# Four pipelined stages whose rounds were looped on every engine, now written out with constant addresses and counts

## Chip, core and metric

The kernel runs on one core of a Trainium2 chip. The metric is the device time in microseconds (us) of one execution. Each engine (TensorE, VectorE, ScalarE, GpSimd, SyncE) has its own instruction stream, and they meet in semaphores. In rows of the profile PE is a matmul of TensorE and PEld its weight load, DVE is VectorE, ACT ScalarE, POOL GpSimd and SP SyncE; a name with q behind it is that engine's sequencer, which handles branches, register work, waits and DMA issues.

## What is computed

Two decoder layers with gated cross attention over B = 32 sequences of L = 128 tokens, D = 128, and a context of S = 120 tokens each, in float32:

```
x = x + tanh(g_xattn[0]) * L0_xattn(layernorm(x), ctx, ctx, mask, bias, ...)  # 16 heads of 8, additive bias, mask
x = x + tanh(g_ffn[0])   * L0_ffn(layernorm(x), w_up, w_down)                 # ternary weights, rms, gelu, 512 wide
x = x + tanh(g_xattn[1]) * L1_xattn(layernorm(x), ctx, Wq, Wk, Wv, Wo)        # 16 heads of 64, no bias
x = x + tanh(g_ffn[1])   * L1_ffn(layernorm(x), w_gate, b_gate, W1, b1, ...)  # 8 experts, the best one for each token
```

The attention bias has the shape (32, 16, 128, 120), 31 MB, and is the largest input. In the last line each token goes to the expert with the highest gate value, and the expert's output is scaled by that softmax probability.

## The kernel before

The work falls into four stages, one behind the other, and each is a software pipeline over rounds. A round takes one sequence (stages 0, 1, 2) or one block of 128 sorted rows (stage 3), and each engine does in round `it` what its place in the pipeline asks for: TensorE may make the scores of `it`, transpose the probabilities of `it - 1` and project `it + 1`.

- Stage 0, `attn0`, 32 sequences. For each four groups of four heads: TensorE makes mask plus scores (L690, L696), VectorE adds the bias and takes the maximum (L1329, L1332), GpSimd subtracts it (L527), ScalarE takes the exponential (L1061), TensorE transposes (L707), ScalarE copies (L1055), TensorE multiplies with the values (L719, L722). VectorE also takes the statistics of the sequence three rounds ahead (L1305), which waits for its x, and of the finished rows (L1290).
- Stage 1, `ffn0`, 32 sequences: up projection (L781), gelu, transposes, down projection.
- Stage 2, `attn1`, 32 sequences: projections in three passes (L846 to L848), scores (L822), VectorE's maxima and differences (L1503, L1506), exponential, GpSimd's scaling (L555), transposes (L841), values (L876), output (L900). Routing of the finished sequence runs beside it, and GpSimd scatters two sequences' rows to DRAM with two indirect DMAs in every second round (L613). VectorE's L1284 normalises a sequence four rounds ahead.
- Stage 3, `expert`, 39 blocks: each takes its rows, the weights of the block's expert, whose number every engine that needs it reads from `block_e` with `value_load`, and stores its rows with an indirect DMA.

The order on each engine is the order of the code: nothing schedules it. What drives the rounds are three helpers. `staged` (stages 0 and 1) writes out the first rounds up to 3 with Python integers, loops over pairs of rounds, and writes out the last; `staged_quads` (stage 2) and `staged_slots` (stage 3) loop over four rounds. With n = 32 and `ahead=3` stage 0 loops rounds 4 to 27; stage 1, with `ahead=1`, rounds 4 to 29; stage 2 rounds 8 to 27; stage 3 rounds 4 to 35 of 39. In a loop the round's number is a register, so an address that depends on it and the count that a wait asks for are computed with register instructions (`REGISTER_ALU`, and `ISA` in the order below); in a written-out round both are constants. SyncE, which issues the loads, has loops of its own: over pairs in stage 0 (`load_seq`, L384), over pairs of context loads in stage 2 (L409) and over four blocks in stage 3.

`load_seq(it)` issues the context of `it + 1`, the mask of `it`, four bias pieces of `it`, each behind the wait that its buffer is free, which is VectorE's bias add of round `it - 2`, and then x of `it + 2` (L339). The x buffer itself is always free. So x of a sequence is issued right behind the last bias add of the round before the one in which VectorE wants it.

Of the kernel before, what the change touches and what calls it, by code (L numbers as in the profile page):

```python
# [38 lines left out]
def live(k, n):  # L39

    return not isinstance(k, int) or 0 <= k < n
# [6 lines left out]

def staged(eng, n, body, ahead=1):

    end = (n - ahead) // 2
    for it in range(max(-ahead, -2), 4):
        body(it, it // 2, it % 2)
    with eng.Fori(2, end) as pair:
        body(pair * 2, pair, 0)
        body(pair * 2 + 1, pair, 1)
    for it in range(end * 2, n + 2):
        body(it, it // 2, it % 2)  # L60


def staged_quads(eng, n, body, ahead, behind):

    first, last = -(-behind // 4), (n - ahead) // 4
    for it in range(-ahead, 4 * first):
        body(it, it // 4, it % 4)
    with eng.Fori(first, last) as turn:
        for k in range(4):
            body(turn * 4 + k, turn, k)  # L70
    for it in range(4 * last, n + behind):
        body(it, it // 4, it % 4)


def staged_slots(eng, n, body):

    for it in range(-1, 4):
        body(it, it // 4, it % 4)
    turns = (n - 1) // 4
    with eng.Fori(1, turns) as turn:  # L80
        for k in range(4):
            body(turn * 4 + k, turn, k)
    for it in range(4 * turns, n + 2):
        body(it, it // 4, it % 4)


def build(nc, x, ctx_in, bias, mask, g_xattn, g_ffn, Wq0, bq0, Wk0, bk0, Wv0, bv0, Wo0, bo0, w_up, w_down,
          Wq1, Wk1, Wv1, Wo1, w_gate, b_gate, W1, b1, W2, b2, out):
    B, L, D = x.shape
# [15 lines left out]
    BLOCKS = NT // 128 + E - 1  # L105
# [5 lines left out]
    with stack:  # L111
# [223 lines left out]
        def _(sp):  # L335
# [47 lines left out]
            sp.dma_start(sorted_rows[SPARE:SPARE + 128, :], blank[:]).then_inc(blanked, 16)  # L383
            with sp.Fori(1, B // 2 - 1) as pair:  # L384
                load_seq(pair * 2, 0)
                load_seq(pair * 2 + 1, 1)
# [13 lines left out]
            def load_ctx(it, par):  # L400

                at_least(sp, c["xcT_pe"], it - 1)
                sp.dma_start(ctx_tok[:, par, :], ctx_in[bass.ds(it, 1), :, :].rearrange("o s d -> (o s) d")).then_inc(ctx1_in[par], 16)
# [4 lines left out]

            with sp.Fori(1, B // 2) as pair:  # L409
                load_ctx(pair * 2, 0)  # L410
                load_ctx(pair * 2 + 1, 1)
# [14 lines left out]
            def load_rows(it, use, slot):  # L426

                if live(it, BLOCKS):

                    at = sp.value_load(block_row[0:1, bass.ds(it, 1)], min_val=0, max_val=SPARE)  # L430
                    at_least(sp, ex["xT_pe"], it - 3)
                    sp.dma_start(rows_n[:, slot, :], sorted_rows[bass.ds(at, 128), 0:D]
                                 ).then_inc(rows_in[slot], 16)
                late, late_slot = it - 2, (slot + 2) % 4
                if live(late, BLOCKS):

                    at = sp.value_load(block_row[0:1, bass.ds(late, 1)], min_val=0, max_val=SPARE)
                    at_least(sp, rows_out[late_slot], (use + (slot - 2) // 4) * 16)
                    sp.dma_start(rows_x[:, late_slot, :], sorted_rows[bass.ds(at, 128), D:REC]
                                 ).then_inc(x_in[late_slot], 16)  # L440

            for it in range(8):
                load_rows(it, it // 4, it % 4)
            with sp.Fori(2, BLOCKS // 4) as turn:
                for k in range(4):
                    load_rows(turn * 4 + k, turn, k)
            for it in range(BLOCKS // 4 * 4, BLOCKS + 2):
                load_rows(it, it // 4, it % 4)
# [3 lines left out]
        def _(pool):  # L452
# [108 lines left out]
            add_bo(0)  # L561
            staged(pool, B, attn0, ahead=3)

            powers_of_var(f, 1, True)

            def ffn_rms(it, half, par):
# [6 lines left out]
                if isinstance(it, int) and it == PART_STEP + 1:  # L573
                    powers_of_var(c, 0, False)

            staged(pool, B, ffn_rms)
            powers_of_var(c, 1, False)

# [53 lines left out]

            pool.wait_ge(ro["tables"], 16)
            staged_quads(pool, B, attn1, ahead=4, behind=5)


# [15 lines left out]

            staged_slots(pool, BLOCKS, store_rows)
            for n in range(4):
# [4 lines left out]
        def _(pe):  # L659
# [109 lines left out]
            pe.wait_ge(bo_set, 1)  # L769
            staged(pe, B, attn0, ahead=3)  # L770

# [28 lines left out]

            staged(pe, B, ffn0)

# [178 lines left out]
            pe.wait_ge(before_set, 1)  # L981
            staged_quads(pe, B, attn1, ahead=4, behind=5)

# [37 lines left out]
            pe.wait_ge(ro["blocks"], 1)  # L1021
            staged_slots(pe, BLOCKS, expert)


        @block.scalar
        def _(act):
# [69 lines left out]

            staged(act, B, attn0, ahead=3)

# [16 lines left out]

            staged(act, B, ffn0)

# [85 lines left out]

            staged_quads(act, B, attn1, ahead=4, behind=5)

# [13 lines left out]

            staged_slots(act, BLOCKS, expert)  # L1220


        @block.vector
        def _(dve):
# [182 lines left out]

            staged(dve, B, attn0, ahead=3)

# [30 lines left out]
            normalise_all(0, 0, f, "xT_pe")  # L1440
            staged(dve, B, ffn0)

# [122 lines left out]
            dve.wait_ge(gate_in, 32)  # L1565
            staged_quads(dve, B, attn1, ahead=4, behind=5)

# [54 lines left out]
            dve.wait_ge(late_in, 16 * 4)  # L1622
            staged_slots(dve, BLOCKS, expert)

# [22 lines left out]
```

## Time and profile before

| | us |
|---|---|
| median of three runs | 988.97 (982.7 to 989.96) |
| the profiled execution | 990.14 |
| its span, first to last instruction | 988.4 |
| PE busy | 852.4 (86%) |
| DVE busy | 736.9 (75%) |
| ACT busy | 539.0 (55%) |
| POOL busy | 478.3 (48%) |

The mean granted TensorE clock is 0.958 of full speed. Stage 0 fills 38 to 313 us of the span, stage 1 327 to 404, stage 2 about 417 to 849, stage 3 864 to the end. A row of busy time by stretch gives the stretch, its length, for PE, PEld, DVE, ACT and POOL in this order (or the one that is named) the busy time and in brackets the number of instructions, then the granted clock, the share of time in which DMA engines were busy, and GB/s.

### The profile page before, as it was taken

The page shows a single profiled execution, that of the slowest core. Times are in us where ns is not written, and L with a number is a line of the kernel's source. Part 1 is how long each engine was busy: PE and PEld are TensorE (multiplying, and loading weights), DVE is VectorE, ACT ScalarE, POOL GpSimd, SP SyncE. Part 2 cuts the span into 40 slices and gives each one's busy share as a digit, 9 for nine tenths or more (in the row PEclk, how much of TensorE's full clock was granted, in tenths as well). Part 3 has the DMA queues.
Part 4 walks back from the last instruction along what each step waited for, and adds up shares of the span by engine and source line. Part 5 has one row for each costly group of instructions (what it writes and reads, how often), then busy time and mean ns, then how long its engine had stood idle before and what let it go on. Part 6 is the DMA issues. An engine that isn't in the chain of part 4 may idle for free.

```text
span 988.4 us, 28737 instructions
## 1 busy us (share of the span) xinstructions
PE 852.4 (86%) x8588; PEld 675.6 (68%) x8589; DVE 736.9 (75%) x1938; ACT 539.0 (55%) x1159; POOL 478.3 (48%) x753
## 2 busy tenths in 40 slices
PE   0687888888887799599999999999999997299995
PEld 0365565556565477489998989898999986156663
DVE  3698999989997577568888888888888885244442
ACT  1265666656665455267666666676666664023321
POOL 2466666676667222314354555554544554223443
PEclk9899999999999799899999999999999998589998
DMA  6455555554554200000000000000000002222221
GB/s 175 111 137 128 134 133 140 133 142 125 137 138 145 70 0 0 6 8 7 7 17 17 18 16 16 16 16 13 16 16 16 12 12 96 71 62 66 70 66 26
DMA packets 107044, 62.59 MB, mean 63 GB/s; under 512 B 77529, under 2 KB 102620, under 8 KB 106864
## 3 DMA queue, kind: packets, MB, share of 16 engines
q1 hardware_dynamic: 103488, 55.59, 22.2%
q0 software_dynamic: 2784, 6.33, 1.9%
q8 instruction: 29, 0.48, 0.2%
q14 instruction: 23, 0.19, 0.1%
q10 hardware_dynamic: 720, 0.00, 0.0%
HBM read 54.38 MB, written 7.97 MB: 63 GB/s over the span
## 4 chain that ended last, share of the span: by engine, by line
PE 46%; issue 22%; POOL 13%; DVE 12%; DMA 2%; ACT 2%; SPq 2%; DVEq 1%; POOLq 1%; ACTq 0%
PE bank L876 6%; PE bank L846 5%; POOL b_t L527 4%; PE bank L998 4%; PE bank L848 4%; PE bank L847 4%; PE bank L1009 3%; DVE mx L1503 3%; PE bank L822 3%; PE bank L841 3%; PE bank L781 3%; PE bank L900 3%; PE bank L790 2%; POOL rstd L500 2%; DVE b_t L1506 1%
## 5 line engine op out<-in xcount | busy, mean ns | idle before, releaser
L555 POOL TENSOR_TENSOR b_t<-b_t,rden 128x480 f32<-128x480 f32 x128 | 125.2, 991 | 205.5 <-DVE rden L1301 205.3
L527 POOL TENSOR_TENSOR b_t<-b_t,mx 128x480 f32<-128x480 f32 x128 | 126.2, 987 | 87.9 <-DVE mx L1332 87.5
L1128 ACT COPY prT<-bank 120x512 f32<-120x512 f32 x128 | 68.9, 590 | 100.7 <-PE bank L841 100.7
L1061 ACT ACTIVATE b_t<-b_t 128x480 f32<-128x480 f32 x128 | 77.6, 606 | 67.0 <-POOL b_t L527 66.7
L1506 DVE TENSOR_TENSOR b_t<-bank,mx 128x480 f32<-128x480 f32 x128 | 84.2, 658 | 12.8
L1329 DVE TENSOR_TENSOR b_t<-bank,w_t 128x480 f32<-128x480 f32 x128 | 83.4, 652 | 13.4 <-PE bank L696 13.1
L1055 ACT COPY prT<-bank 120x512 f32<-120x512 f32 x128 | 71.3, 583 | 31.5 <-PE bank L707 31.5
L846 PE MATMUL bank<-xcT_hi,w_hi 128*128 128x256 f32 (+1 forms) x256 | 80.0, 313 | 8.1 <-DVE r_lg L1535 2.9
L1332 DVE TENSOR_REDUCE mx<-b_t 128x4 f32<-128x480 f32 x128 | 83.6, 653 | 4.4
L1503 DVE TENSOR_REDUCE mx<-bank 128x4 f32<-128x480 f32 x128 | 83.1, 649 | 3.4 <-PE bank L822 3.4
L1296 DVE TENSOR_REDUCE den<-b_t 128x4 f32<-128x480 f32 x128 | 81.6, 637 | 0.5 <-ACT b_t L1134 0.5
L1134 ACT ACTIVATE b_t<-b_t 128x480 f32<-128x480 f32 x128 | 77.6, 609 | 1.8 <-DVE b_t L1506 1.4
L707 PEld LDWEIGHTS bank<-ident,b_t 128*120 128x120 f32 x512 | 56.7, 139 | 23.8 <-ACT b_t L1061 21.1
L847 PE MATMUL bank<-xcT_lo,w_hi 128*128 128x256 f32 (+1 forms) x256 | 72.6, 284 | 0.0
L848 PE MATMUL bank<-xcT_hi,w_lo 128*128 128x256 f32 (+1 forms) x256 | 72.3, 282 | 0.0
L841 PE MATMUL bank<-ident,b_t 128*120 128x128 f32 x512 | 69.3, 278 | 2.2 <-POOL b_t L555 2.1
L707 PE MATMUL bank<-ident,b_t 128*120 128x128 f32 x512 | 69.0, 278 | 0.0
L822 PE MATMUL bank<-k,proj_t 64*128 64x120 f32 x1024 | 65.6, 278 | 1.2 <-DVE o1T L1554 0.8
L876 PE MATMUL bank<-prT,work 120*64 120x128 f32 x1024 | 64.7, 280 | 2.1 <-ACT prT L1128 2.1
L900 PE MATMUL bank<-wo,o1T 128*128 128x128 f32 x512 | 64.2, 280 | 0.6 <-DVE o1T L1554 0.6
L822 PEld LDWEIGHTS bank<-k,proj_t 64*128 64x128 f32 x1024 | 59.7, 188 | 6.9 <-issue 6.9
L1607 DVE TENSOR_TENSOR work<-bank,b_t 128x512 f32<-128x512 f32 x39 | 27.0, 692 | 48.3 <-PE bank L998 48.3
(229 smaller groups left out, 2147.4 us busy)
## 6 DMA issues: line engine op xcount, KB each, us to landing
w_t<-in_fside_Bx16xSxS SPq DMA_DIRECT2D x128, 240.0 KB, 2.8
ctx_tok<-in_ctx SPq DMA_DIRECT2D x64, 60.0 KB, 2.0
work<-sorted_rows SPq DMA_DIRECT2D x39, 65.0 KB, 1.8
work<-sorted_rows SPq DMA_DIRECT2D x39, 64.0 KB, 1.8
xs<-in_x SPq DMA_DIRECT2D x32, 64.0 KB, 2.3
w_t<-in_L_ffn_W SPq DMA_DIRECT2D x1, 2048.0 KB, 8.6
b_t<-in_L_ffn_b SPq DMA_DIRECT2D x1, 2048.0 KB, 7.6
mask_i<-in_mask_Bx1xSxS_ik SPq DMA_DIRECT2D x32, 60.0 KB, 2.0
```

The costliest lines, as they stand in the source:

```text
L527: pool.tensor_tensor(s, s, mx[:, par, HB * j:HB * j + HB].unsqueeze(2).to_broadcast([L, HB, S]), ALU.subtract).then_inc(a["shifted"], 1)
L555: pool.tensor_tensor(p, p, rden[:, par, HB * j:HB * j + HB].unsqueeze(2).to_broadcast([L, HB, S]), ALU.mult).then_inc(s["normed"], 1)
L707: mm = pe.transpose(bank[4 + j % 2][0:S, n * L:n * L + L], sc[:, npar, HB * j + n, :], ident[:])
L822: mm = pe.matmul(bank[2 * g + r][:, n * S:n * S + S], q1[rows, here, n_, par, :], k1[rows, here, n_, par, :], start=(n == 0), stop=(n == H ...
L841: mm = pe.transpose(b_[0:S, n * L:n * L + L], sc[:, npar, HB * j + n, :], ident[:])
L846: pe.matmul(b_, hi_l, hi_r, start=first_, stop=False, skip_group_check=True)
L847: pe.matmul(b_, hi_l, lo_r, start=False, stop=False, skip_group_check=True)
L848: return pe.matmul(b_, lo_l, hi_r, start=False, stop=last, skip_group_check=True)
L876: mm = pe.matmul(bank[g][64 * r:64 * r + 64, n * L:n * L + L], v1[:, npar, HD1 * head:HD1 * head + HD1], prT[:, HB * (2 * g + r) + n, :], ...
L900: mm = pe.matmul(bank[7][:, 0:D], o1T[:, n, :], wo1[:, n, :], start=(n == 0), stop=(n == C1 - 1))
L1503: dve.reduce_max(m, s, AX_X).then_inc(c["max"], 1)
L1506: dve.tensor_tensor(sc[:, par, HB * j:HB * j + HB, :], s, m.unsqueeze(2).to_broadcast([L, HB, S]), ALU.subtract).then_inc(c["shifted"], 1)
```

## The change

The three helpers lose their loops, and with them the argument that names the engine: each calls the body with Python integers from the first round to the last. The load queue's loops in stages 0, 2 and 3 go the same way. No arithmetic, no DMA, no buffer and no semaphore is changed. Lines behind the helpers have numbers lower by 20 to 25.

```diff
-def staged(eng, n, body, ahead=1):
-
-
-
-    end = (n - ahead) // 2
-    for it in range(max(-ahead, -2), 4):
+def staged(n, body, ahead=1):
+
+    for it in range(max(-ahead, -2), n + 2):
         body(it, it // 2, it % 2)
-    with eng.Fori(2, end) as pair:
-        body(pair * 2, pair, 0)
-        body(pair * 2 + 1, pair, 1)
-    for it in range(end * 2, n + 2):
-        body(it, it // 2, it % 2)
-
-
-def staged_quads(eng, n, body, ahead, behind):
+def staged_quads(n, body, ahead, behind):
 
-    first, last = -(-behind // 4), (n - ahead) // 4
-    for it in range(-ahead, 4 * first):
+    for it in range(-ahead, n + behind):
         body(it, it // 4, it % 4)
-    with eng.Fori(first, last) as turn:
-        for k in range(4):
-            body(turn * 4 + k, turn, k)
-    for it in range(4 * last, n + behind):
-        body(it, it // 4, it % 4)
-
-
-def staged_slots(eng, n, body):
-
-    for it in range(-1, 4):
-        body(it, it // 4, it % 4)
-    turns = (n - 1) // 4
-    with eng.Fori(1, turns) as turn:
-        for k in range(4):
-            body(turn * 4 + k, turn, k)
-    for it in range(4 * turns, n + 2):
+def staged_slots(n, body):
+
+    for it in range(-1, n + 2):
         body(it, it // 4, it % 4)
...
-            with sp.Fori(1, B // 2 - 1) as pair:
+            for pair in range(1, B // 2 - 1):
                 load_seq(pair * 2, 0)
                 load_seq(pair * 2 + 1, 1)
...
-            with sp.Fori(1, B // 2) as pair:
+            for pair in range(1, B // 2):
                 load_ctx(pair * 2, 0)
                 load_ctx(pair * 2 + 1, 1)
...
-            for it in range(8):
-                load_rows(it, it // 4, it % 4)
-            with sp.Fori(2, BLOCKS // 4) as turn:
-                for k in range(4):
-                    load_rows(turn * 4 + k, turn, k)
-            for it in range(BLOCKS // 4 * 4, BLOCKS + 2):
+            for it in range(BLOCKS + 2):
                 load_rows(it, it // 4, it % 4)
...
-            staged(dve, B, attn0, ahead=3)
+            staged(B, attn0, ahead=3)
```

VectorE in stage 0, before: the end of the loop's second round, the back edge, and what follows when the loop is left. `b_t` is the buffer of scores, `xs` holds x, `a_...` are stage 0's semaphores.

```order
L1352 RECIPROCAL rden<-bank 128x128 [waits a_pv_pe]
L1355 TENSOR_TENSOR o0T<-bank,rden 128x128 [waits a_y_pe,a_rden]
L1359 ISA [waits a_bo,a_y_pe]
L1359 TENSOR_TENSOR xs<-bank,xs 128x128
L1290 ISA [waits a_x]
L1290 BN_STATS stats_all<-xs 128x6
L56 REGISTER_ALU
L56 COMPARE_AND_BRANCH
L1329 TENSOR_TENSOR b_t<-bank,w_t 128x480 [waits a_s_pe,a_t_pe,bias_in00]
L1332 TENSOR_REDUCE mx<-b_t 128x4 [waits a_biased]
L1305 BN_STATS stats<-xs 128x6 [waits x0_in1]
```

The same place in the changed kernel, where one round meets the next:

```order
L1327 RECIPROCAL rden<-bank 128x128 [waits a_pv_pe]
L1330 TENSOR_TENSOR o0T<-bank,rden 128x128 [waits a_y_pe,a_rden]
L1334 TENSOR_TENSOR xs<-bank,xs 128x128 [waits a_bo,a_y_pe]
L1265 BN_STATS stats_all<-xs 128x6 [waits a_x]
L1304 TENSOR_TENSOR b_t<-bank,w_t 128x480 [waits a_s_pe,a_t_pe,bias_in10]
L1307 TENSOR_REDUCE mx<-b_t 128x4 [waits a_biased]
L1280 BN_STATS stats<-xs 128x6 [waits x0_in0]
```

The branch with its addition is gone, and each wait that had an instruction of its own (`ISA`) to compute its count or its address is now part of the instruction that it guards.

The load queue in stage 0, before: the second half of the loop over pairs (context, mask, bias pieces, x).

```order
L357 ISA [waits a_biased]
L357 DMA w_t<-in_fside_Bx16xSxS_0 128x4x120
L36 REGISTER_ALU
L357 ISA [waits a_biased]
L357 DMA w_t<-in_fside_Bx16xSxS_0 128x4x120
L36 REGISTER_ALU
L357 ISA [waits a_biased]
L357 DMA w_t<-in_fside_Bx16xSxS_0 128x4x120
L339 ISA [waits a_ln]
L339 DMA xs<-in_x 128x128
L384 REGISTER_ALU
L384 COMPARE_AND_BRANCH
```

The same piece in the changed kernel, one whole sequence:

```order
L325 DMA ctx_tok<-in_ctx 120x128 [waits a_xcT_pe]
L333 DMA mask_i<-in_mask_Bx1xSxS_ik 128x120 [waits a_mask]
L337 DMA w_t<-in_fside_Bx16xSxS_0 128x4x120 [waits a_biased] x4
L319 DMA xs<-in_x 128x128 [waits a_ln]
L325 DMA ctx_tok<-in_ctx 120x128 [waits a_xcT_pe]
```

Between the issues no instruction for registers is left; the DMAs and their order are the same.

## Rows read from the trace of the kernel before

**Rows 1.** Busy time by stretch, stage 0: written out, looped, written out

```profile
55.40:72.20 16.80, 14.65 (x205) 9.98 (x205) 15.95 (x34) 10.73 (x24) 11.85 (x16) 1.00 0.57 140
72.20:83.60 11.40, 8.81 (x103) 5.47 (x104) 8.11 (x17) 5.37 (x12) 5.99 (x8) 0.85 0.48 116
92.50:212.94 120.44, 103.06 (x1431) 70.39 (x1429) 111.99 (x238) 75.81 (x168) 83.39 (x112) 1.00 0.56 136
212.94:222.85 9.91, 8.44 (x101) 4.85 (x100) 8.02 (x17) 5.47 (x12) 5.95 (x8) 0.83 0.51 126
282.91:291.33 8.42, 7.35 (x104) 5.00 (x103) 7.98 (x17) 5.37 (x12) 5.92 (x8) 1.00 0.57 142
```

**Rows 2.** Timeline of VectorE, stage 0: a back edge, and between written-out rounds

```profile
109.74 0.66 DVE L1329 TENSOR_TENSOR b_t<-bank,w_t 128x480 f32<-128x480 f32 x1 [0.45 <-PE bank L696]
...
63.84 0.66 DVE L1329 TENSOR_TENSOR b_t<-bank,w_t 128x480 f32<-128x480 f32 x1 [0.17 <-PE bank L696]
```

**Rows 3.** Busy time by stretch, stage 2: written out, first looped round, nineteen more

```profile
471.44:509.33 37.89, 37.85 (x399) 34.91 (x398) 32.06 (x91) 25.91 (x56) 17.46 (x30) 1.00 0.04 14
522.01:536.94 14.93, 12.88 (x134) 11.77 (x133) 12.78 (x29) 9.03 (x19) 7.35 (x11) 1.00 0.07 23
536.94:780.87 243.93, 241.05 (x2518) 220.58 (x2517) 205.48 (x582) 165.78 (x353) 118.86 (x210) 1.00 0.04 15
```

**Rows 4.** L781 alone (stage 1), then L998 alone (stage 3), by stretch

```profile
332.76:337.37 4.61, 2.15 (x4) 1.00 0.02 4
337.37:398.27 60.90, 26.61 (x52) 1.00 0.00 0
...
873.10:875.82 2.72, 1.02 (x2) 1.00 0.24 49
875.82:966.25 90.43, 35.85 (x64) 1.00 0.29 68
```

**Rows 5.** Timeline, stage 2: VectorE L1284 and GpSimd L613, in two rounds

```profile
497.91 0.34 DVE L1284 TENSOR_SCALAR xn<-xs,mean_all,scale_all 128x128 f32<-128x128 f32 x1
...
497.94 0.98 POOL L613 DMA_INDIRECT sorted_rows<-stage,place  x1 [0.30 <-issue]
...
523.38 2.51 DVE L1284 TENSOR_SCALAR xn<-xs,mean_all,scale_all 128x128 f32 x1
...
522.86 0.97 POOL L613 DMA_INDIRECT sorted_rows<-stage,place  x1 [0.30 <-issue]
```

**Rows 6.** Issue to landing of x, loads of 98-300, 70.2 and 80.2 us

```profile
DMA to landing us min/median/max: 2.2/2.3/2.5
...
69.73 0.37 SPq L357 DMA_DIRECT2D w_t<-in_fside_Bx16xSxS  x1
70.33 0.36 SPq L339 DMA_DIRECT2D xs<-in_x  x1
...
DMA to landing us min/median/max: 4.5/4.5/4.5
...
DMA to landing us min/median/max: 3.5/3.5/3.5
```

**Rows 7.** Code loads on q8 in 70.5-71.0 and in 80.3-80.6 us

```profile
q8 instruction: 1, 0.02, 24.4%
...
q8 instruction: 1, 0.02, 25.6%
```

**Rows 8.** Timeline of the round that starts at 72.2: who waited

```profile
74.94 0.29 DVE L1305 BATCH_NORM_STATS2 stats<-xs 128x6 f32 x1 [1.37 <-DMA xs<-in_x]
...
79.12 0.30 PE L762 MATMUL bank<-ident,xn 128*128 128x128 f32 x1 [2.59 <-ACT prT L1055]
```

**Rows 9.** DMA queues in 50-88, 87.1-282.9 (all rows), 282.9-313 and 430-570.5 us

```profile
q8 instruction: 4, 0.07, 1.0%
...
q1 hardware_dynamic: 57473, 26.58, 55.5%
...
q8 instruction: 4, 0.07, 0.9%
...
q8 instruction: 12, 0.20, 0.6%
```

More of the change, by code:

```diff
@@ L561, in _ @@
             add_bo(0)
-            staged(pool, B, attn0, ahead=3)
+            staged(B, attn0, ahead=3)
             powers_of_var(f, 1, True)
@@ L574, in ffn_rms @@
                     powers_of_var(c, 0, False)
-            staged(pool, B, ffn_rms)
+            staged(B, ffn_rms)
             powers_of_var(c, 1, False)
@@ L633, in _ @@
             pool.wait_ge(ro["tables"], 16)
-            staged_quads(pool, B, attn1, ahead=4, behind=5)
+            staged_quads(B, attn1, ahead=4, behind=5)
             out_rows = out.rearrange("b l d -> (b l) d")
@@ L651, in store_rows @@
                                             ).then_inc(rows_out[oslot], 16)
-            staged_slots(pool, BLOCKS, store_rows)
+            staged_slots(BLOCKS, store_rows)
             for n in range(4):
@@ L769, in _ @@
             pe.wait_ge(bo_set, 1)
-            staged(pe, B, attn0, ahead=3)
+            staged(B, attn0, ahead=3)
             pe.wait_ge(a["x"], B)
@@ L799, in ffn0 @@
                     mm.then_inc(f["t_pe"], 1)
-            staged(pe, B, ffn0)
+            staged(B, ffn0)
             def attn1(it, turn, slot):
@@ L981, in _ @@
             pe.wait_ge(before_set, 1)
-            staged_quads(pe, B, attn1, ahead=4, behind=5)
+            staged_quads(B, attn1, ahead=4, behind=5)
             pe.wait_ge(ro["seen"], B)
@@ L1021, in _ @@
             pe.wait_ge(ro["blocks"], 1)
-            staged_slots(pe, BLOCKS, expert)
+            staged_slots(BLOCKS, expert)
         @block.scalar
@@ L1095, in attn0 @@
                     exponent(3)
-            staged(act, B, attn0, ahead=3)
+            staged(B, attn0, ahead=3)
             def ffn0(it, half, par):
@@ L1114, in ffn0 @@
                     act.copy(gelT[:, npar, :, :].rearrange("p c l -> p (c l)"), bank[2 + npar][:]).then_inc(f["gelT"], 1)
-            staged(act, B, ffn0)
+            staged(B, ffn0)
             def attn1(it, turn, slot):
@@ L1202, in attn1 @@
                     act.copy(xcT_hi[:, slot, :], bank[7][:, 0:L + S]).then_inc(c["hi"], 1)
-            staged_quads(act, B, attn1, ahead=4, behind=5)
+            staged_quads(B, attn1, ahead=4, behind=5)
             def expert(it, use, slot):
@@ L1218, in expert @@
                                    ).then_inc(ex["hidT"], 1)
-            staged_slots(act, BLOCKS, expert)
+            staged_slots(BLOCKS, expert)
         @block.vector
@@ L1406, in _ @@
             dve.tensor_tensor(bo0_bc[:], bank[7][:, 0:D], bo0_bc[:], ALU.add).then_inc(bo_set, 1)
-            staged(dve, B, attn0, ahead=3)
+            staged(B, attn0, ahead=3)
             scales(f, 1, a["row_stats"], True)
@@ L1440, in _ @@
             normalise_all(0, 0, f, "xT_pe")
-            staged(dve, B, ffn0)
+            staged(B, ffn0)
             scales(c, 1, f["row_stats"], False)
@@ L1565, in _ @@
             dve.wait_ge(gate_in, 32)
-            staged_quads(dve, B, attn1, ahead=4, behind=5)
+            staged_quads(B, attn1, ahead=4, behind=5)
             count = bank[0][0:1, 0:E]
@@ L1622, in _ @@
             dve.wait_ge(late_in, 16 * 4)
-            staged_slots(dve, BLOCKS, expert)
+            staged_slots(BLOCKS, expert)
 _INS = ['x', 'ctx_1024', 'fside_Bx16xSxS2_0', 'mask_Bx1xSxS2_ik1', 'g_xattn', 'g_ffn', 'L0_xattn_Wq', 'L0_xattn_bq',
```

## The prediction, made before the changed kernel ran

> **What bounds the kernel now.** The busy table puts TensorE first and VectorE second, but one average says little about four stages, so the view to read is the busy time by stretch, with the stretches laid on the starts of rounds. This kernel has its own control experiment in it: `staged`, `staged_quads` and `staged_slots` already write the first and last rounds of each stage out, and loop over the middle. So the same round can be read both ways.
>
> Stage 0 (first attention). Two written-out rounds take 16.80 us and a later one 8.42, so 8.41 each; fourteen looped rounds take 120.44 us, 8.60 each [rows 1]. The timeline of VectorE shows where the difference sits: at the loop's back edge the next bias add starts at 109.74 after 0.45 us of idleness, where a written-out round has 0.17 [rows 2]. VectorE is busy in 111.99 of those 120.44 us, TensorE in 103.06 [rows 1]: VectorE is the stage's bottleneck, and its idle time is the stage's.
>
> Stage 2 (second attention). Three written-out rounds take 37.89 us (12.63 each), and TensorE is busy in 37.85 of them: it is the bottleneck. Nineteen looped ones take 243.93 us (12.84 each), with TensorE busy in 241.05, so it stands idle 0.15 us a round that it didn't before [rows 3].
>
> Feed-forward and experts. Two written-out feed-forward rounds take 4.61 us (2.305 each), 26 looped ones 60.90 (2.342 each). One full written-out expert round takes 2.72 us, 32 looped ones 90.43 (2.826 each) [rows 4]. In the experts TensorE's sequencer still reads the expert's number for every block, in both kernels.
>
> **The change part by part.** All of it is sequencer work: branches, additions to registers and waits that need a computed value go away. Arithmetic, DMAs and their order stay, as the order of instructions on VectorE and the load queue shows.
>
> *Back edges and register work*, by the difference of the two kinds of round times the number looped: stage 0, 24 x (8.60 - 8.41) = 4.7 us; feed-forward, 26 x (2.342 - 2.305) = 1.0; stage 2, 19 x (12.84 - 12.63) = 4.0; experts, 32 x (2.826 - 2.72) = 3.4. Together 13.1 us. I take these nearly at face value, since the limiting engine is the same in both kinds of round. The experts' share is the least certain, with one full written-out round at full clock to compare.
>
> *The first looped round of stage 2* takes 14.93 us, 2.3 more than 12.63 [rows 3]. VectorE's L1284 took 2.51 us there; it began 0.52 us after GpSimd's second indirect DMA L613. In the written-out round at 497.91 VectorE came 0.03 us ahead of that DMA and took 0.34 [rows 5]. Entering the loop had set VectorE back. Without the loop the order of 497.91 should hold: a gain of 2.3. If it doesn't, nothing is gained here (or worse, below).
>
> *The first looped round of stage 0* takes 11.40 us, 3.0 more than 8.41 [rows 1]. This looks like the price of entering a loop, but the chain says otherwise. VectorE idled 1.37 us for the load of x: issued at 70.33, wanted at 73.57, there at 74.8, 4.5 us after issue where 22 later loads took 2.2 to 2.5 [rows 6, 8]. TensorE then stood 2.59 us for want of L1055 [rows 8], and its granted clock over the round was 0.85, so part of it ran at the lower level, 1.2 GHz [rows 1]. What else moved at 70.8? A load of code, on queue q8 [rows 7]. The next x load, at 80.2, had a q8 load within 0.4 us behind it and took 3.5 us [rows 6, 7]; the round that wanted it shows no such wait.
>
> *Code loads* are what the change adds. With written-out rounds q8 brings 4 blocks of some 16 KB in the 38 us from 50 to 88; in the 196 us that follow, all looped, it brings none [rows 9]. So new code costs a load per 9.5 us, and stage 0 will have about 20 loads more, 28 in all. Of the eight seen around stage 0's written-out rounds, four of them in its last 30 us [rows 9], two lengthened an x load and one cost time, 3.0 us. At one in eight, 28 loads give 3 to 4 such rounds. They should be milder than the one seen: the slack of an x load is 3.24 - 2.3 = 0.9 us, and the load queue, which now issues without computing registers ahead of each bias piece and each x, should issue x some 0.2 to 0.3 us sooner (an estimate: its last bias piece was issued from 69.73 to 70.10 and x from 70.33 [rows 6], with only register work and a met wait between). I take three rounds at 2.0 us, 6.0 in all, between the 1.2 of VectorE's wait alone and the full 3.0. The bounds: none, as for six of the eight loads seen; and seven (2 in 8 of 28) at 3.0, 21 us. In stage 2 the written-out rounds had 12 such loads in 140 us [rows 9] and TensorE was busy throughout the three measured ones [rows 3]: no cost. Feed-forward and experts have slower instruction streams; no cost taken.
>
> Beside these rows stands the Trainium skill, "Runtime: NRT & Kernel Launch", section "Instruction fetch mechanics": straight code is streamed a block ahead, the cost mostly hidden, while a taken branch out of a window of two blocks waits for a fetch. By the first half the 6.0 would be 0 and the kernel about 6 us faster than forecast (the first rival). By the second every back edge would cost a fetch; the trace disagrees, since no q8 load stands in 196 us of looping [rows 9].
>
> *The dip at 212.94 to 222.85*: a looped round of 9.91 us with granted clock 0.83, 1.5 us too long [rows 1]. No branch explains it; I keep it.
>
> *Nothing* for the code's size at the start and for SyncE's loops in stage 2 and the experts: they wait for others.
>
> The sum: 13.1 + 2.3 + 3.0 (the round at 72.2, whose like is counted in the 6.0) - 6.0 = 12.4 us. The profiled execution took 990.1 us (span 988.4); 990.1 - 12.4 = 977.7. The median of the three runs is 989.0, from which the same sum gives 976.6. I forecast **977 us**.
>
> **The rivals.**
> 1. *Code loads are free, and the first looped rounds were bad luck that leaves.* For it: six of eight code loads in stage 0 cost nothing, and the fastest of the three runs, 982.7, shows that some 6 us of the 989 are accidents. Against it: the one stall seen lines up with a load to half a microsecond. Gain 18.4, perhaps the dip's 1.5 too: 969 to 971 us.
> 2. *Code loads bite harder.* Stage 0 keeps being VectorE-bound, so each delay adds up; six rounds at 3.0 us are 18, 12 more than counted, and the gain shrinks to about 0.4 us; five at 2.5 leave 5.9. For it: both code loads that began within half a microsecond behind an x issue lengthened it. Against it: the two after 50 us and the four in the stage's last rounds did no harm. 983 to 989 us.
> 3. *The slower side: L1284 meets GpSimd in every second round of stage 2.* Rounds written out are all alike, so the meeting is missed every time or hit every time. At 497.91 VectorE led by 0.03 us only [rows 5]. If removing register work shifts GpSimd ahead by half a microsecond, each even round pays 2.3 us; ten to twelve of them are 23 to 28 us, the 2.3 of the sum goes as well, and the kernel ends near 1003. It turns slower than before from the sixth such round (12.4 / 2.3 = 5.4). Against it: the nineteen looped rounds behind the first took 243.93 us in all [rows 3], which leaves no room for another such meeting, though the loop gave VectorE and GpSimd several distances.
> 4. *The code does not run as its text says*, a loop left or work added: the order shows neither, and 0 gain would be 989.
>
> **How the numbers follow.** The forecast has 0.50 (its own spread 972 to 982), rival 1 0.20, rival 2 0.20, rival 3 0.05, rival 4 and anything unforeseen 0.05. The range of 8 in 10 reaches from the middle of rival 1 to the near half of rival 2: 968 to 985. One per cent of 989 is 9.9 us, about what a measurement of this kernel can tell from no change, so faster means below 979.1. That holds rival 1 and some 0.42 of the forecast's 0.50: 0.62. Slower means above 998.9: rival 3 and a little, 0.06. The rest, 0.32, is within 1%.
>
> **What the profile of the changed kernel would show.** Right: rounds of stage 0 at 8.4 us with VectorE's idle of 0.45 gone, rounds of stage 2 at 12.63, feed-forward at 2.30, experts at 2.72; no register additions on the engines; q8 bringing 16 KB every 9 to 12 us through stages 0 and 2; and three or so rounds of stage 0 that are 1 to 3 us too long, each with an x load of over 3.2 us. Wrong: if stage 0 has no such round (rival 1), or one in every four (rival 2); if L1284 stands at 2.5 us in every second round (rival 3); if the experts keep 2.8 us, since then their time lies in reading the expert's number and not in the loop; or if a sequencer runs dry of code, which would show as idle time with nothing waited for, just behind a code load.

## The result and the profile after

The changed kernel takes 971.7 us (970.27 to 973.35, four runs) against 986.8 us before (982.7 to 989.96; a fourth run, of 984.6 us, has joined the three whose median was 989.0), a ratio of 0.985 with a 95% interval of 0.9824 to 0.9875: 1.5% faster. It lies inside the range, 5.3 us under the 977 that were forecast. The profiled execution took 972.26 us, span 970.5, which is 17.9 us less than the profiled one of before, where 12.4 were forecast. VectorE, ScalarE and GpSimd are busy nearly as long as they were. TensorE shows 13.3 us less for the same 8588 matmuls, half of it in the experts, where the granted clock is full both times, so its busy time was not all work. Queue q8 brings 1.20 MB of code, where it brought 0.48. One execution of a later kernel, x first with loops kept, took 1665.7 us and is in none of the figures. The page, then the DMA queues in 87.1 to 282.9 us [rows 9]:

```profile
PE 839.1 (86%) x8588; PEld 673.0 (69%) x8588; DVE 733.3 (76%) x1937; ACT 536.2 (55%) x1159; POOL 476.0 (49%) x753
q8 instruction: 73, 1.20, 0.5%
...
q1 hardware_dynamic: 57628, 26.64, 53.7%
q8 instruction: 19, 0.31, 0.7%
q14 instruction: 12, 0.10, 0.2%
```

Where did the 17.9 us come from? The first start of each stage's leading instruction divides both spans (bias add, up projection, scores, expert's first matmul), each piece with the way to the next stage:

| piece | before, from to | after, from to | change |
|---|---|---|---|
| head | 0 to 38.3 | 0 to 38.5 | +0.2 |
| stage 0 | 38.3 to 327.7 | 38.5 to 323.4 | -4.4 |
| stage 1 | 327.7 to 428.5 | 323.4 to 422.7 | -1.5 |
| stage 2 | 428.5 to 864.8 | 422.7 to 855.5 | -3.5 |
| stage 3 | 864.8 to 988.4 | 855.5 to 970.5 | -8.6 |

Half of the gain is in the experts. Busy time by stretch of the changed kernel, laid on rounds as in rows 1, 3 and 4 (stage 0: two rounds, round 4, five rounds, round 23; stage 2: round 8, the nineteen behind it; stage 3: 32 rounds; last the same 32 rounds of the kernel before, with all engines, where rows 4 have L998 alone):

```profile
55.66:72.48 16.82, 14.68 (x205) 9.97 (x205) 15.95 (x34) 10.73 (x24) 11.83 (x16) 1.00 0.53 136
72.49:81.22 8.73, 7.34 (x103) 4.99 (x103) 8.04 (x17) 5.36 (x12) 5.94 (x8) 1.00 0.55 139
141.29:183.37 42.08, 36.71 (x512) 24.95 (x511) 39.88 (x85) 26.84 (x60) 29.57 (x40) 1.00 0.55 141
234.20:244.97 10.77, 8.75 (x103) 5.42 (x103) 8.04 (x17) 5.37 (x12) 5.99 (x8) 0.84 0.49 121
...
516.27:532.58 16.31, 14.47 (x134) 13.29 (x133) 13.09 (x30) 9.02 (x19) 7.61 (x12) 0.90 0.06 21
532.58:773.28 240.70, 239.53 (x2518) 220.29 (x2517) 203.07 (x580) 164.67 (x353) 117.64 (x210) 1.00 0.05 16
...
866.09:948.47 82.38, 80.69 (x481) 57.45 (x480) 42.56 (x97) 27.64 (x64) 37.61 (x64) 1.00 0.30 76
...
875.82:966.25 90.43, 87.40 (x480) 57.47 (x480) 42.67 (x96) 27.61 (x64) 37.59 (x64) 1.00 0.29 68
```

Stage 0 runs at 42.08 / 5 = 8.42 us a round, where the loop had 8.60 [rows 1]. Two things stand out against it: round 23 with 10.77 us, and round 8 of stage 2, which was 2.3 us too long before [rows 3] and is now 3.7 us too long. Both are told by who waited. First VectorE in stage 0: all its waits for x between 72 and 250 us, then the wait in round 23, the issue of that x, its way to landing, and the code load a microsecond behind the issue (window 232.9 to 233.1):

```profile
DVE stats L1280 <- DMA xs<-in_x: 2.4, 5, 0.9
...
236.45 0.29 DVE L1280 BATCH_NORM_STATS2 stats<-xs 128x6 f32<-128x128 f32 x1 [0.88 <-DMA xs<-in_x]
...
231.98 0.51 SPq L319 DMA_DIRECT2D xs<-in_x  x1
...
DMA to landing us min/median/max: 4.5/4.5/4.5
...
q8 instruction: 1, 0.02, 49.8%
```

Five rounds wait for x, 2.4 us in all. Then the scores' round 8: VectorE's L1259 (L1284 before) begins 0.32 us inside GpSimd's indirect DMA, where at 523.38 it began 0.52 us inside [rows 5], and ends at 520.16, when the two L530 behind the DMA are through (518.13 + 1.94 = 520.07):

```profile
517.47 2.69 DVE L1259 TENSOR_SCALAR xn<-xs,mean_all,scale_all 128x128 f32<-128x128 f32 x1
...
517.15 0.97 POOL L588 DMA_INDIRECT sorted_rows<-stage,place  x1 [0.30 <-issue]
518.13 1.94 POOL L530 TENSOR_TENSOR b_t<-b_t,rden 128x480 f32<-128x480 f32 x2
```

TensorE's granted clock in that round is 0.90: it stood waiting, and part of the round ran at the lower level.

The same two instructions meet in every second round. In the ten other such rounds from 492 us on, VectorE starts between 0.08 us ahead of the second DMA and 0.14 us inside it, and is not held. The furthest of them, with a scaling behind the DMA as in round 8:

```profile
571.90 0.34 DVE L1259 TENSOR_SCALAR xn<-xs,mean_all,scale_all 128x128 f32<-128x128 f32 x1
...
571.76 0.97 POOL L588 DMA_INDIRECT sorted_rows<-stage,place  x1 [0.30 <-issue]
572.75 1.00 POOL L530 TENSOR_TENSOR b_t<-b_t,rden 128x480 f32<-128x480 f32 x1
```

So two tenths of a microsecond decide. In the twelve traces of this case every start 0.01 to 0.16 us inside that second DMA took 0.34 or 0.35 us, and all nine starts 0.32 to 0.52 us inside it, each in round 8, took 2.5 to 2.7. What moves VectorE to 0.32 us in this one round is open.

### The profile page after: what moved, and what is told of

It is laid out like the page before. It is cut to its first block, busy times and chain, and to the rows that moved or that the text cites. A ratio compares the mean times of both kernels' runs of the same rounds, so it can differ in the third digit from the quotient of the medians.

```text
span 970.5 us, 25486 instructions
## 1 busy us (share of the span) xinstructions
PE 839.1 (86%) x8588; PEld 673.0 (69%) x8588; DVE 733.3 (76%) x1937; ACT 536.2 (55%) x1159; POOL 476.0 (49%) x753
## 4 chain that ended last, share of the span: by engine, by line
PE 44%; issue 21%; POOL 16%; DVE 13%; DMA 2%; ACT 2%; SPq 1%; POOLq 0%; DVEq 0%; ACTq 0%
PE bank L851 6%; PE bank L797 6%; PE bank L821 5%; PE bank L816 5%; PE bank L875 5%; POOL b_t L502 4%; PE bank L823 4%; PE bank L822 4%; DVE b_t L1304 4%; POOL out_x L622 4%; DVE mx L1307 2%; PE bank L671 2%; POOL rms L546 2%; PE bank L665 1%; DVE xn L1291 1%
## 5 line engine op out<-in xcount | busy, mean ns | idle before, releaser
L530 POOL TENSOR_TENSOR b_t<-b_t,rden 128x480 f32<-128x480 f32 x128 | 125.1, 990 | 208.7 <-DVE rden L1276 208.5
L823 PE MATMUL bank<-xcT_hi,w_lo 128*128 128x256 f32 (+1 forms) x256 | 72.2, 282 | 0.0
L851 PEld LDWEIGHTS bank<-prT,work 120*64 120x64 f32 x1024 | 58.0, 141 | 6.5 <-ACT prT L1103 2.9
```

The lines of the kernel that those rows point to most:

```text
L530: pool.tensor_tensor(p, p, rden[:, par, HB * j:HB * j + HB].unsqueeze(2).to_broadcast([L, HB, S]), ALU.mult).then_inc(s["normed"], 1)
L823: return pe.matmul(b_, lo_l, hi_r, start=False, stop=last, skip_group_check=True)
L851: mm = pe.matmul(bank[g][64 * r:64 * r + 64, n * L:n * L + L], v1[:, npar, HD1 * head:HD1 * head + HD1], prT[:, HB * (2 * g + r) + n, :], ...
```

## The experiments

Each was timed in five rounds against the kernel before.

**Stage 3 alone written out.** The kernel before, with `staged_slots` and the load queue's last loop as in the change.

```diff
 def staged_slots(eng, n, body):
+    for it in range(-1, n + 2):
+        body(it, it // 4, it % 4)
+    return
...
-            for it in range(8):
-                load_rows(it, it // 4, it % 4)
-            with sp.Fori(2, BLOCKS // 4) as turn:
-                for k in range(4):
-                    load_rows(turn * 4 + k, turn, k)
-            for it in range(BLOCKS // 4 * 4, BLOCKS + 2):
+            for it in range(BLOCKS + 2):
                 load_rows(it, it // 4, it % 4)
```

> The kernel before with stage 3 (experts) alone written out, on every engine and the load queue. Theory A, the experts are bound by the sequencers' own work, so every register instruction removed is time: all of the 8.7 us that stage 3 lost in the changed kernel's trace comes back here, 38 round starts in 98 us instead of 106.5, and the kernel is 8 to 10 us faster. Rival, the prediction's price (a written-out round takes 2.72 us and the rest of the gain came in with the other stages, by the clock or by the end of stage 2): 3 to 4 us faster.

Measured: 980.2 us against 987.9, ratio 0.9919 (0.9902 to 0.9937), 8.0 us by the ratio. Rounds 4 to 35 take 82.92 us (before 90.43 [rows 4]):

```profile
871.54:954.46 82.92, 81.12 (x482) 57.45 (x480) 42.73 (x97) 27.64 (x64) 37.73 (x65) 1.00 0.30 75
```

So the experts alone give 8 us, and my price of 3.4 was too low. In the looped rounds of the kernel before, TensorE's weight loads wait for nothing but their own sequencer ("issue"), 33 us in all; in the changed kernel this is 21 us:

```profile
PEld bank L1009 <- issue: 15.1, 32, 0.7
PEld bank L998 <- issue: 10.3, 32, 0.7
PEld bank L1003 <- issue: 7.7, 32, 0.2
```

The rows of that sequencer say with what. In the kernel before: work on the expert's number, one register addition, the loop's own work, with its set-up at 874.7; that is inside the stretch 873.10 to 875.82 which I had taken as a pure written-out round [rows 4]. In the changed kernel (second fence) the additions and branches are gone, the reading stays.

```profile
L995 PEldq FUSED_REGOPS  x63: 42/151/165, 864.4 to 970.8; - x63
L996 PEldq ALU_OP  x32: 32/32/36, 875.6 to 963.3; - x32
L80 PEldq COMPARE_BRANCH  x8: 76/208/208, 886.0 to 965.3; - x8
L80 PEldq MOVE  x1: 29/29/29, 874.7 to 874.7; - x1
```

```profile
L970 PEldq TENSOR_LOAD <-block_e x39: 297/302/492, 854.6 to 952.5; - x39
L970 PEldq FUSED_REGOPS  x39: 151/151/165, 855.1 to 952.8; - x39
```

**The same without the load queue.** `staged_slots` written out, the load queue's loop kept.

> The kernel before with stage 3 written out on TensorE, VectorE, ScalarE and GpSimd; the load queue keeps its loop. Theory A, TensorE's sequencer sets the pace of the experts: all or nearly all of the 8 us that stage 3 gave when the load queue was written out too. Rival, the load queue, which reads two registers from memory and issues two DMAs in every round, sets it: rounds stay at 2.8 us and under 3 us are gained.

Measured: 981.6 against 988.5 us, ratio 0.9931 (0.9914 to 0.9948), 6.8 us. The same 32 rounds take 83.94 us:

```profile
870.94:954.88 83.94, 81.00 (x483) 57.47 (x480) 42.71 (x97) 27.61 (x64) 37.69 (x65) 1.00 0.31 74
```

Nearly all of the gain is the engines'. The load queue has at most the one microsecond between 82.92 and 83.94, and even that is not shown: the intervals overlap, and three kernels with this same stage 3 (the changed one, its repeat, x first) have 82.4, 81.9 and 82.8 us in their traces.

**Stage 0 alone written out.** `staged` returns after a plain loop if its body is `attn0`, and the load queue's first loop is a Python loop.

```diff
+    if body.__name__ == "attn0":
+        for it in range(max(-ahead, -2), n + 2):
+            body(it, it // 2, it % 2)
+        return
...
-            with sp.Fori(1, B // 2 - 1) as pair:
+            for pair in range(1, B // 2 - 1):
```

> The kernel before with stage 0 alone written out, on every engine and the load queue. Theory A, back edges cost 0.2 us a round and new code costs a delayed x load now and then: rounds at 8.41 us, some five of them 0.3 to 2.4 us too long, each with a q8 load 0.6 to 1.0 us behind the issue of x; stage 0 shorter by 4 to 5 us, the kernel 3 to 5 us faster. Rival, code loads harmless and the long rounds of the changed kernel an accident: 7.7 us (4.7 for back edges, 3.0 for the stalled round).

Measured: 983.2 against 987.9 us, ratio 0.9945 (0.9926 to 0.9965), 5.4 us, between the two. In its profile VectorE waited for x twice only, 0.5 us, and no dip of the clock fell in the stage. Its twelve runs spread from 978.4 to 987.7 us, and the profiled one, 979.7, is among the fastest. I read the spread as the long rounds being there or not from run to run, but only the profiled run shows its rounds.

```profile
DVE stats L1309 <- DMA xs<-in_x: 0.5, 2, 0.2
...
514.27:527.05 12.78, 12.78 (x134) 11.78 (x133) 10.63 (x29) 8.60 (x19) 7.75 (x11) 1.00 0.09 27
```

The second row is a surprise: round 8 of stage 2, which is looped here as before, takes 12.78 us and not 14.9. So 2.2 us of this profile's gain are not stage 0's.

**Stage 2 alone written out.** `staged_quads` as in the change, and the load queue's context loop.

```diff
 def staged_quads(eng, n, body, ahead, behind):
+    for it in range(-ahead, n + behind):
+        body(it, it // 4, it % 4)
+    return
...
-            with sp.Fori(1, B // 2) as pair:
+            for pair in range(1, B // 2):
```

> The kernel before with stage 2 alone written out, on every engine and the load queue. Theory A, the long round 8 (L1284 of VectorE held behind GpSimd's indirect DMA) has nothing to do with entering a loop and stays, at 14.9 to 16.3 us: the stage gains only its back edges and register work, 3 to 4 us minus up to 1.4 for a TensorE at its lower level behind that round, so the kernel is 2 to 4 us faster. Rival, the long round belongs to the loop's entry and the changed kernel's long round is a separate accident: 12.63 us for round 8 and 6 us faster.

Measured: 982.8 against 987.9 us, ratio 0.9948 (0.9934 to 0.9962), 5.1 us, above theory A's 2 to 4 and below the rival's 6. The round decides between them: with no loop to enter, round 8 still takes 14.71 us.

```profile
519.81:534.52 14.71, 12.87 (x134) 11.78 (x133) 12.98 (x30) 8.91 (x19) 7.46 (x12) 1.00 0.07 23
```

Long without a loop here, short with one in the run above: the long round is not the loop's.

**x first, loops kept.** The load queue issues x of `it + 2` ahead of the context, mask and bias of `it`; its buffer is free, and the semaphore it waits for was met two rounds earlier.

```diff
             def load_seq(it, par):
 
+                if live(it + 2, B):
+                    load_x(it + 2, par)
                 if live(it + 1, B) and not (isinstance(it, int) and it == 0):
...
-                if live(it + 2, B):
-                    load_x(it + 2, par)
```

> The kernel before, all loops kept; the load queue issues x of it + 2 ahead of the context, mask and bias of it, not behind them. Theory A, the 3.0 us that round 4 of stage 0 is too long come from an x load delayed by a code load, not from entering the loop: round 4 at 8.4 us, no wait of VectorE for x, the kernel 2 to 4 us faster. Rival, entering the loop costs it: round 4 stays at 11.4 us and the kernel is the same.

Measured: 984.7 against 987.9 us, ratio 0.9973 (0.9955 to 0.9991), 2.7 us. Round 4 is as any other, at full clock, and VectorE has no wait for x in stage 0, though x still takes up to 3.3 us to land:

```profile
72.15:80.51 8.36, 7.23 (x103) 4.92 (x103) 7.97 (x17) 5.37 (x12) 5.95 (x8) 1.00 0.58 139
...
DMA to landing us min/median/max: 2.2/2.3/3.3
```

The 3.0 us of [rows 1] were a late x, not the entry into a loop. Two other kernels that enter the same loop with x last bear this out: round 4 takes 8.88 us with stage 3 alone written out, and 8.72 with its engines alone. The later dip is another matter: it is here too, in round 20 (10.00 us, granted clock 0.83), with no wait for x in the stage.

**The changed kernel again**, as base of the next three.

> The changed kernel once more, as the base of the next three on the same chip: 970 to 974 us. Round 8 of stage 2 is the one to look at: 12.7 us where L1259 of VectorE misses GpSimd's indirect DMA, 14.7 to 16.3 where it meets it.

Measured: 973.1 against 986.5 us, ratio 0.9869 (0.9847 to 0.9891). Round 8 of stage 2 takes 16.3 us again, and VectorE waits for x in five rounds again (2.8 us). A sixth wait, of 1.1 us, lies ahead of them, in the stage's first round: that x took 4.2 us to land with no code load on q8 in that time.

**x first, in the changed kernel**, with the edit above.

> The changed kernel with x of it + 2 issued ahead of the context, mask and bias of it. Theory A, code loads delay x and nothing else in stage 0: no round of stage 0 over 8.5 us behind the first two but for a dip of TensorE's clock, the stage's 4.2 us of long rounds gone, the kernel 2 to 5 us faster than the changed one. Rival, the code loads hold up the engines themselves (a sequencer without code) or the bias pieces: the long rounds stay, the same time.

Measured: 967.6 us, ratio 0.9804 (0.9781 to 0.9827), 5.5 us under its base. Rounds 4 to 27 of stage 0 take 202.05 us, 24 x 8.42, not one of them long, and x lands up to 4.3 us after its issue with nobody waiting:

```profile
72.27:274.32 202.05, 176.16 (x2449) 119.74 (x2449) 191.50 (x408) 128.78 (x288) 142.23 (x192) 1.00 0.58 141
...
DMA to landing us min/median/max: 2.4/2.6/4.3
```

In rounds 4 to 27, 20 pieces of code are loaded here as in its base, so there the code loads harmed stage 0 through x alone. No engine ran out of code, and the bias pieces came in time. These rounds give 4.2 us in the two profiles. Another 1.5 come from the first two rounds (18.53 us in the base, 17.04 here), which are written out in every kernel here: that was the late x without a code load.

**Number kept.** TensorE and VectorE read a block's expert number once, and the load queue its first row once.

```diff
-                    e = pe.value_load(block_e[0:1, bass.ds(it, 1)], min_val=0, max_val=E - 1)
+                    e = kept[it] = pe.value_load(block_e[0:1, bass.ds(it, 1)], min_val=0, max_val=E - 1)
...
-                    e = pe.value_load(block_e[0:1, bass.ds(old, 1)], min_val=0, max_val=E - 1)
+                    e = kept.pop(old)
...
```

> The changed kernel with the block's expert number (TensorE, VectorE) and first row (load queue) read once and kept in a register for the second use two rounds later, not read twice. Theory A, the sequencers' own work sets the pace of the experts: rounds fall from 2.57 us on average to 2.3 to 2.45 and the kernel is 3 to 8 us faster than the changed one. Rival, the experts are now bound by the matmuls or by the rows' DMAs: rounds stay at 2.5 and the same time.

Measured: 969.3 us, ratio 0.9816 (0.9789 to 0.9844), 3.8 us under its base. 32 rounds take 78.10 us (82.38 in the changed kernel):

```profile
867.12:945.22 78.10, 77.46 (x482) 57.35 (x480) 42.63 (x97) 27.64 (x64) 37.65 (x65) 1.00 0.32 79
```

The matmuls are the same; only sequencer work was taken away, and the rounds are shorter. This is the direct proof for the experts, for the sequencers together: TensorE's, VectorE's and the load queue's lost a read each, and the run does not separate them. That TensorE's is the one rests on the waits above: its weight loads now wait 13 us for "issue". What comes next is in sight too: waits of the weight loads for the DMA of rows grow from none before through 2.5 us in the changed kernel to 5.9 us here.

**Late scatter.** GpSimd's indirect DMAs behind the scaling of groups 2 and 3.

```diff
                 if par == 1 and live(pair, B // 2):
                     count_rows(pair, slot // 2)
-                    place_rows(pair, turn - 1, slot // 2)
                 if live(it, B):
                     scale_probs(it, par, 2, c)
                     scale_probs(it, par, 3, c)
+                if par == 1 and live(pair, B // 2):
+                    place_rows(pair, turn - 1, slot // 2)
```

> The changed kernel with GpSimd's scatter of routed rows (the two indirect DMAs L588) moved in its order behind the scaling of groups 2 and 3 of the same round. Theory A, round 8 of stage 2 is long because VectorE's L1259 starts inside an indirect DMA and is then held until the two L530 behind it are through: with nothing of the kind queued behind the DMA the round falls to 12.7 us and the kernel is up to 3.7 us faster than the changed one, or the same in runs that missed the meeting anyway. Rival, the DMAs now meet another two-input or normalising instruction of VectorE in every second round: 0.5 to 2 us more in each of 16, 8 to 30 us slower.

Measured: 972.1 us, ratio 0.9858 (0.9834 to 0.9882), 1.0 us under its base and no difference that the intervals show. But round 8 is cured: GpSimd's two scalings now lie ahead of the DMAs, and VectorE's L1260, which starts 0.13 us inside the first of them, takes 0.34 us:

```profile
516.62:529.26 12.64, 12.64 (x134) 11.72 (x133) 10.73 (x30) 8.60 (x19) 7.10 (x12) 1.00 0.08 27
...
517.81 0.34 DVE L1260 TENSOR_SCALAR xn<-xs,mean_all,scale_all 128x128 f32<-128x128 f32 x1
...
517.68 1.08 POOL L588 DMA_INDIRECT sorted_rows<-stage,place  x1 [0.16 <-issue]
```

This does not show that the scalings behind the DMA were the cause. In the changed kernel a start 0.14 us inside was not held either, with a scaling behind the DMA; the move changed the distance and the order together. Most of the 3.7 us were given back: from the last round's scores to the first expert matmul it takes 49.8 us, where the base has 46.5. The likely reason is that the last scatters, for which the experts' first loads wait, come later too; it was tested only by what follows.

**All three**, the late scatter only in rounds below 20 of stage 2.

```diff
+                    if it >= 20:
+                        place_rows(pair, turn - 1, slot // 2)
...
+                if par == 1 and live(pair, B // 2) and it < 20:
+                    place_rows(pair, turn - 1, slot // 2)
```

> The changed kernel with all three edits: x issued ahead of the bias pieces, the expert number and first row kept in registers, and the scatter behind the scaling, the last only in rounds below 20 of stage 2, so that the last scatters, for which the experts wait, are not later. If the three gains are separate (5.5 us in stage 0, 3.6 in the experts, 3.7 in round 8 of stage 2), 959 to 963 us. If the experts or the way from stage 2 to them give one of them back, 963 to 968.

Measured: 957.1 against 988.5 us, ratio 0.9678 (0.9661 to 0.9695): 3.2% faster than before and the fastest kernel here, some 2 us below the 959 to 963 that the three gains add up to. The way to the experts is 45.0 us. The experts' 32 rounds take 76.50 us, TensorE is busy in all of them, and it is now their bottleneck:

```profile
856.97:933.47 76.50, 76.50 (x481) 57.35 (x480) 42.53 (x97) 27.63 (x64) 37.74 (x65) 1.00 0.33 81
```

## Why the prediction was right, and where it was not

Direction and range held, and the forecast of 12.4 us was 5.5 us short of the profile's 17.9. That it came so near is in part luck: the experts gave 4.6 us more than I had put down and round 8 of stage 2 gave 3.7 us less, and the two errors offset each other. By its own steps:

- *Back edges and register work in stages 0, 1 and 2* (4.7, 1.0 and 4.0 us). Near: 24 x (8.60 - 8.42) = 4.3 in stage 0, 1.1 in the feed-forward, 243.93 - 240.70 = 3.2 in stage 2. The kernel's own written-out rounds were a good measure, since the bottleneck was the same in both kinds of round.
- *Experts* (3.4 us). The term that was mis-sized most: 90.43 - 82.38 = 8.0 in the profile, 8.0 with that stage alone. The one written-out round I had taken as the price, 2.72 us, held the loop's set-up and the first register work of the looped round behind it. I had written that their share was the least certain, but looked no further at who was late in them. The sequencers were: taking another read of the number away shortened the rounds again. Nor was it the only full written-out round at full clock, as I had claimed. Rounds 36 and 37 of the kernel before are written out too, and they stood in its trace:

```profile
966.25:968.82 2.57, 2.54 (x16) 1.80 (x15) 1.25 (x4) 0.86 (x2) 1.17 (x2) 1.00 0.32 77
968.82:971.28 2.46, 2.46 (x16) 1.80 (x15) 1.25 (x4) 0.86 (x2) 1.18 (x2) 1.00 0.23 57
```

  By their mean of 2.515 us the term would have been 32 x (2.826 - 2.515) = 10.0, nearer to 8.0 than 3.4 was.
- *First looped round of stage 2* (2.3 us gained). Wrong. I took entering the loop as what set VectorE back. The round stayed long in the changed kernel (16.31) and with stage 2 alone written out (14.71), and was short once with the loop in place (12.78). What the runs show in its place: VectorE starting 0.3 to 0.5 us inside an indirect DMA behind which GpSimd has two scalings queued, and held until these are through. It comes in round 8 alone, since in the other even rounds VectorE starts at most 0.14 us inside. That the loss is no price of the loop is shown; what sets the distance is open. The mechanism of rival 3 was thus real, but not repeated in each even round.
- *First looped round of stage 0*. Right that it was a late x and no price of a loop: with x issued first and the loops kept, 2.7 us came back (0.9 to 4.4 by the interval).
- *Code loads* (6.0 us, three rounds at 2.0). The mechanism was right, the count low and the price high: five rounds wait for x, 2.4 us of waiting, and the long ones among rounds 4 to 27 add up to 4.2 us over 8.42, 2.4 of them in round 23, where a wait of 0.88 us was followed by a round at a granted clock of 0.84. With x ahead of the rest they go to nothing; of the 5.5 us that this gives, some 4.2 are theirs. The chances of rivals 1 and 2 were both tied to this one term; the time came out near rival 1's, but not by rival 1's mechanism: the code loads were not free, and the experts paid for them.
- *The dip* of 1.5 us at 212.94, which I had kept, does not stand by itself in the changed kernel; the one stretch of its rounds 4 to 27 at the lower level lies behind the late x of round 23. The dip is there with x first and loops kept (round 20), and in neither written-out kernel with x first. Why is open.
- *Left over*: 0.7 us between stages 1 and 2 and 1.7 between 2 and 3 for which there was no term. Kernels with stage 3 written out, the late scatter aside, take 44.2 to 46.5 us for that last way and the others 47.7 to 48.3, so some of it belongs to stage 3's code; what of it was not tried.

The three stages alone gave 8.0, 5.4 and 5.1 us, 18.5 together, while the whole change gave 13 to 15. The likely reason that they don't add up is that whether x is late, and whether VectorE meets the DMA, changes with the position of the code and with the run: against the changed kernel, the profile with stage 0 alone written out is 3.5 us shorter in round 8 of stage 2 and 3.6 us in stage 0's rounds 4 to 27. One profile of each kernel doesn't prove it.

The Trainium skill, "Runtime: NRT & Kernel Launch", section "Instruction fetch mechanics", has the cost of streaming straight code mostly hidden. For the engines that run the code this trace agrees: stage 2's nineteen rounds take 12.67 us each with a load in nearly each of them. For a DMA in flight at the time it does not: x landed after 4.5 us and not 2.5. From the same section I had also drawn that every back edge would cost a fetch. That was too wide: it speaks of a taken branch whose target lies outside the window, and the absence of fetches in stage 0's short loop is no case against it.

## What to carry to other kernels

Writing a loop out pays where a sequencer is the bottleneck, so look there first: short rounds with many small waits and register reads, here the experts, gave 8.6 us in the profile, as much as the two long stages together (7.9). Written-out code isn't free: its loads delay the DMA that has the least slack, so issue that one first. And a kernel's own peeled rounds are the best price list, if the round is checked for the loop's set-up at its end and for a clock change in its middle, and if the rounds behind the loop are read as well as those ahead of it.

## What the runs showed of the hardware

- Behind a loop's back edge VectorE stood idle for 0.45 us, against 0.17 without it, waiting for TensorE's scores [rows 2]. Its own addition and branch take 0.04 and 0.06 us; TensorE's branch takes 0.21.
- A 16 KB code load that began 0.15 to 1.65 us after a 64 KB load of x was issued went with a landing 3.5 to 4.8 us after the issue, in every such case among the loads of x issued later than 50 us, over the twelve traces. Without a code load from the issue to 1.8 us behind it, x landed after at most 2.7 us, but for three loads of 2.9 to 3.3 us whose code load began less than 0.1 us ahead of the issue.
- A VectorE normalisation of 0.34 us, started 0.32 to 0.52 us inside a GpSimd indirect DMA with two more GpSimd instructions queued, took 2.5 to 2.7 us, until these were through. Started ahead of the DMA or up to 0.16 us inside it, with such an instruction queued or not, it took 0.34 or 0.35; so it did 0.94 to 0.98 us inside the first of two such DMAs, with some 0.1 us of it left and 0.3 us of idleness behind it.
